# Second convolution of a GNN block: seven products at evaluation points in place of nine halved ones

**Profiler page.** How to read it: one execution, slowest core, us unless ns; L and a number is a source line. 1 busy time by engine, 2 the same in 40 slices (tenths; PEclk the granted TensorE clock), 3 DMA queues, 4 the chain that set the end, 5 groups by cost and what they waited for, 6 DMA issues and landing times.

```text
span 312.4 us, 5842 instructions
## 1 busy us (share of the span) xinstructions
PE 294.6 (94%) x2030; PEld 268.2 (86%) x2030; DVE 257.0 (82%) x621; ACT 179.8 (58%) x330; POOL 25.9 (8%) x36
## 2 busy tenths in 40 slices
PE   6978679899899999999999999999999999999985
PEld 6877668699898999889998999899988999899864
DVE  6699997998999898978897789969897888755362
ACT  1676493799339851895449751994269554530340
POOL 7200300400002000200020000200020000100000
PEclk9999999999999999999999999999999999999996
DMA  6990049276057303930095106730292001001101
GB/s 187 254 206 4 1 123 218 66 150 121 2 132 168 106 3 86 192 111 17 2 216 132 58 3 136 165 105 2 52 213 74 0 21 49 3 0 39 31 13 54
DMA packets 28320, 27.45 MB, mean 88 GB/s; under 512 B 2532, under 2 KB 19956, under 8 KB 28164
## 3 DMA queue, kind: packets, MB, share of 16 engines
q1 hardware_dynamic: 27272, 26.62, 36.7%
q0 software_dynamic: 160, 0.07, 0.5%
q10 hardware_dynamic: 860, 0.40, 0.4%
HBM read 22.88 MB, written 4.19 MB: 87 GB/s over the span
## 4 chain that ended last, share of the span: by engine, by line
PE 79%; issue 8%; DVE 5%; DMA 3%; ACT 2%; SPq 1%; POOL 1%; DVEq 0%; POOLq 0%
PE bank L1131 21%; PE bank L1133 21%; PE bank L1132 21%; PE bank L1243 4%; PE bank L1212 3%; PE bank L1186 2%; PE bank L1301 2%; SPq L278 1%; DMA place<-in_x 1%; DMA edge_m<-in_L_gnn_conv_w 1%; PE bank L1233 1%; PE bank L1353 1%; ACT x_norm L410 1%; POOL rstd L349 1%; PE bank L1310 1%
## 5 line engine op out<-in xcount | busy, mean ns | idle before, releaser
L1131 PE MATMUL bank<-a_hi,w_hi 128*128 128x248 f32 (+2 forms) x328 | 93.8, 286 | 6.2 <-DVE w_lo L872 3.6
L1133 PE MATMUL bank<-a_hi,w_lo 128*128 128x248 f32 (+2 forms) x328 | 91.1, 278 | 0.0
L1132 PE MATMUL bank<-a_lo,w_hi 128*128 128x248 f32 (+2 forms) x328 | 91.0, 278 | 0.0
L1131 PEld LDWEIGHTS bank<-a_hi,w_hi 128*128 128x128 f32 x328 | 61.9, 189 | 8.0 <-issue 5.2
L1132 PEld LDWEIGHTS bank<-a_lo,w_hi 128*128 128x128 f32 x328 | 62.0, 189 | 0.6
L1133 PEld LDWEIGHTS bank<-a_hi,w_lo 128*128 128x128 f32 x328 | 61.8, 188 | 0.0
L349 POOL TENSOR_TENSOR rstd<-var_eps,halves 128x8 f32<-128x8 f32 (+1 forms) x9 | 14.1, 1569 | 199.9 <-DVE var_eps L681 199.9
L1131 PE MATMUL bank<-h_hi,w_hi 128*128 128x512 f32 x64 | 27.2, 425 | 0.7 <-ACT h_hi L437 0.6
L485 ACT ACTIVATE nmp_hi<-bank 128x512 fp32r<-128x512 f32 x16 | 9.5, 592 | 28.7 <-PE bank L1243 28.7
L1132 PE MATMUL bank<-h_lo,w_hi 128*128 128x512 f32 x64 | 25.4, 396 | 0.0
L1133 PE MATMUL bank<-h_hi,w_lo 128*128 128x512 f32 x64 | 25.3, 396 | 0.0
(11 more groups left out here) (157 smaller groups left out, 662.0 us busy)
## 6 DMA issues: line engine op xcount, KB each, us to landing
adj_in<-in_adj SPq DMA_DIRECT2D x64, 256.0 KB, 6.2
place<-in_x SPq DMA_DIRECT2D x32, 64.0 KB, 2.4
out<-x_slot SPq DMA_DIRECT2D x32, 64.0 KB
out<-place SPq DMA_DIRECT2D x30, 64.0 KB
x_slot<-in_x SPq DMA_DIRECT2D x28, 64.0 KB, 2.3
place<-in_L_gnn_conv_w SPq DMA_DIRECT2D x1, 1088.0 KB, 7.7
place<-in_L_gnn_w_ih SPq DMA_DIRECT2D x1, 384.0 KB, 5.9
x_slot<-in_x ACTq DMA_DIRECT2D x4, 64.0 KB, 2.3
```

What stands on the lines that cost most here:

```text
L1131: pe.matmul(out, w_hi[:, mat, :], hi, start=start, stop=False)
L1132: pe.matmul(out, w_hi[:, mat, :], lo, start=False, stop=False)
L1133: final = pe.matmul(out, w_lo[:, mat, :], hi, start=False, stop=stop)
```

**Timings so far.**

| what | value |
|---|---|
| time, median of three runs | 313.8 us (313.05 to 315.37) |
| profiled execution, first to last instruction | 312.4 us |
| TensorE busy (PE) | 294.6 us, 94% |
| TensorE weight loads (PEld) | 268.2 us, 86% |
| VectorE busy (DVE) | 257.0 us, 82% |
| ScalarE busy (ACT) | 179.8 us, 58% |
| GpSimd busy (POOL) | 25.9 us, 8% |
| chain that ended last | PE 79%, of it 63% in `split_product`; issue 8%; DVE 5% |
| mean granted TensorE clock | 0.992 |

**Reference program.**

```python
h = jnp.maximum(_layernorm(x, axis=-1), 0.0)
# block, with this h as its x
xc = jnp.transpose(x, (0, 2, 1))
h = relu(_bn(_conv1d(xc, conv1_w, 0), ...))          # 1 tap
h = _bn(_conv1d(h, conv2_w, 8), ...)                 # 17 taps, 128 x 128 each
x_conv = jnp.transpose(relu(h + xc), (0, 2, 1))
s = x @ w_se.T + b_se
dist = sq[:, :, None] + sq[:, None, :] - 2.0 * einsum('bnd,bmd->bnm', s, s)
A = jnp.exp(-dist) * mask
x_nmp = einsum('bnm,bmd->bnd', A, relu(x @ w_msg.T + b_msg))
gi = concatenate([x_conv, x_nmp], -1) @ w_ih.T + b_ih
gh = x @ w_hh.T + b_hh
r, z = sigmoid(gi_r + gh_r), sigmoid(gi_z + gh_z)
n = tanh(gi_n + r * gh_n)
result = x_in + (1.0 - z) * n + z * x
```

**Patch.** The second convolution's products are taken at seven evaluation points (1/2, 1, -1, 2, -2, 0 and infinity) of the polynomial in the four phases: seven products of five matrices each, 35 in place of 41, every one over the 32 node blocks with no padding column. The operands at five of the points are computed from the phases on GpSimd (`points`: twelve instructions a batch, 4,352 elements a partition); for the first batch VectorE makes three of them. The matrices at the points are combined from the taps before their transposition, on VectorE and in part on GpSimd (`taps_at_two`, `taps_at_ends`), and are split into high and low parts out of PSUM. The results are put together on ScalarE (`first_out`) and VectorE (`conv_begun`, `diff_and_sum`, `conv_one`, `conv_two`, `conv_end`). In the diff below, removed lines that stand above in the kernel, and declarations, are left out.

```diff
+        COEFS = {"P1": -1 / 9, "M1": 1 / 3, "M1_neg": -1 / 3, "P2": 1 / 60, "M2": -1 / 36, "M2_neg": 1 / 36,
+                 "H0": 4 / 45, "H1": -8 / 45, "H2": 16 / 45, "H3": -32 / 45, "ZERO": 1 / 2, "INF": 1.0}
...
+        POINTS = ("H", "P1", "M1", "P2", "M2", "ZERO", "INF")
+        SHIFTS = (-2, -1, 0, 1, 2)
+        U_AT = {name: i for i, name in enumerate(POINTS[:5])}
+        PHASE = 5
+        OPERAND = {**U_AT, "ZERO": 5, "INF": 6}
+        SUM_AT, QUAD_AT, QUARTER_AT = 9, 11, 13
+        CONV1 = 0
+        FIRST_MAT = {name: 1 + i * len(SHIFTS) for i, name in enumerate(POINTS)}
+        HH = 1 + len(POINTS) * len(SHIFTS)
...
+        SLOT_OF = {"H": (B_CA, 0), "P1": (B_CB, 0), "M1": (B_CB, 1), "P2": (B_CA, 0), "M2": (B_CA, 1), "ZERO": (B_CB, 0),
+                   "INF": (B_CB, 1)}
...
+            x01, x23 = a1_f[:, PHASE:PHASE + 2], a1_f[:, PHASE + 2:PHASE + 4]
+            sums, quads, quarters = (a1_f[:, at:at + 2] for at in (SUM_AT, QUAD_AT, QUARTER_AT))
+            def far_points(t, done):
+                pool.tensor_scalar(quads, x23, 4.0, None, ALU.mult).then_inc(eval_tmp, 1)
+                pool.wait_ge(eval_tmp, done + 1)
+                pool.tensor_tensor(quads, x01, quads, ALU.add).then_inc(eval_tmp, 1)
+                pool.wait_ge(eval_tmp, done + 2)
+                pool.tensor_scalar(quads[:, 1], quads[:, 1], 2.0, None, ALU.mult).then_inc(eval_tmp, 1)
+                pool.wait_ge(eval_tmp, done + 3)
+                pool.tensor_tensor(a1_f[:, U_AT["P2"]], quads[:, 0], quads[:, 1], ALU.add).then_inc(far_ready, 1)
+                pool.tensor_tensor(a1_f[:, U_AT["M2"]], quads[:, 0], quads[:, 1], ALU.subtract).then_inc(far_ready, 1)
+            def near_points(t, done):
+                pool.tensor_tensor(sums, x01, x23, ALU.add).then_inc(eval_tmp, 1)
+                pool.tensor_scalar(quarters, x23, 0.25, None, ALU.mult).then_inc(eval_tmp, 1)
+                pool.wait_ge(eval_tmp, done + 2)
+                pool.tensor_tensor(quarters, x01, quarters, ALU.add).then_inc(eval_tmp, 1)
+                pool.tensor_tensor(a1_f[:, U_AT["P1"]], sums[:, 0], sums[:, 1], ALU.add).then_inc(near_ready, 1)
+                pool.tensor_tensor(a1_f[:, U_AT["M1"]], sums[:, 0], sums[:, 1], ALU.subtract).then_inc(near_ready, 1)
+                pool.wait_ge(eval_tmp, done + 3)
+                pool.tensor_scalar(quarters[:, 1], quarters[:, 1], 0.5, None, ALU.mult).then_inc(eval_tmp, 1)
+                pool.wait_ge(eval_tmp, done + 4)
+                pool.tensor_tensor(a1_f[:, U_AT["H"]], quarters[:, 0], quarters[:, 1], ALU.subtract).then_inc(near_ready, 1)
+            def points(t):
+                pool.wait_ge(a1f_ready, 2 * t + 2)
+                pool.wait_ge(a1lo_ready["near"], t)
+                pool.wait_ge(a1lo_ready["far"], t)
+                near_points(t, 7 * (t - 1) + 3)
+                far_points(t, 7 * (t - 1) + 7)
+            def taps_at_two():
+                pool.wait_ge(tap_t, 1)
+                pool.wait_ge(tap_ends, 3)
+                pool.wait_ge(tap_pad, 2)
+                pool.wait_ge(near_ready, 3)
+                pool.wait_ge(far_ready, 2)
+                pool.tensor_tensor(p_nat, t_next2[:, :, 1:3, :], t_here[:, :, 1:3, :], ALU.subtract).then_inc(tap_p, 1)
+                pool.wait_ge(tap_p, 1)
+                pool.tensor_scalar(p_nat[:, :, 0, :], p_nat[:, :, 0, :], 2.0, None, ALU.mult).then_inc(tap_p, 1)
+                pool.wait_ge(tap_p, 2)
+                pool.wait_ge(wT_done, splits_until("H1"))
+                pool.tensor_tensor(plus_two, p_nat[:, :, 1, :], p_nat[:, :, 0, :], ALU.add).then_inc(tap_two, 1)
+                pool.wait_ge(tap_two, 1)
+                pool.tensor_tensor(minus_two, p_nat[:, :, 1, :], p_nat[:, :, 0, :], ALU.subtract).then_inc(tap_two, 1)
+            def taps_at_ends():
+                pool.wait_ge(tap_q, 3)
+                for e in range(2):
+                    pool.tensor_tensor(ends_nat[:, 5 * e:5 * e + 5, :], q_nat[:, :, 2 + e, :], q_nat[:, :, e, :],
+                                       ALU.subtract).then_inc(tap_far, 1)
+            pool.wait_ge(a1f_ready, 2)
+            far_points(0, 0)
+            taps_at_two()
+            taps_at_ends()
+            norm_rstd(2, slice(0, PB))
             for t in range(1, NP):
...
+                points(t)
+                if t + 1 < NP:
+                    norm_rstd(t + 2, slice(0, PB))
...
+            def first_out(s, e):
+                act.wait_ge(product_done[("M1", "M2")[e]], s + 1)
+                act.wait_ge(coef_ready, 1)
+                wait(act, sum_ready[e], 2 * s)
+                act.activation(two_of(first_of[e][:, :]), slot(("P1", "P2")[e]), ACT.Identity,
+                               bias=(bn_shift[:, 1:2], zero_col[:, :])[e], scale=coef(("P1", "P2")[e])
+                               ).then_inc(first_ready[e], 1)
...
+            def near_points_first():
+                dve.wait_ge(a1f_ready, 2)
+                x01, x23 = a1_f[:, PHASE:PHASE + 2], a1_f[:, PHASE + 2:PHASE + 4]
+                sums, quarters = (a1_f[:, at:at + 2] for at in (SUM_AT, QUARTER_AT))
+                dve.tensor_tensor(sums, x01, x23, ALU.add).then_inc(near_tmp, 1)
+                dve.scalar_tensor_tensor(quarters, x23, 0.25, x01, ALU.mult, ALU.add).then_inc(near_tmp, 1)
+                dve.wait_ge(near_tmp, 1)
+                dve.tensor_tensor(a1_f[:, U_AT["P1"]], sums[:, 0], sums[:, 1], ALU.add).then_inc(near_ready, 1)
+                dve.tensor_tensor(a1_f[:, U_AT["M1"]], sums[:, 0], sums[:, 1], ALU.subtract).then_inc(near_ready, 1)
+                dve.wait_ge(near_tmp, 2)
+                dve.scalar_tensor_tensor(a1_f[:, U_AT["H"]], quarters[:, 1], -0.5, quarters[:, 0], ALU.mult, ALU.add
+                                         ).then_inc(near_ready, 1)
+            def a1_low(t, part):
+                dve.wait_ge(a1hi_ready[part], t + 1)
+                to, src = A1_PARTS[part]
+                dve.tensor_tensor(a1_lo[:, to], a1_f[:, src], a1_hi[:, to].bitcast(F32), ALU.subtract
+                                  ).then_inc(a1lo_ready[part], 1)
...
+            def conv_begun(s):
+                dve.wait_ge(product_done["H"], s + 1)
+                dve.wait_ge(hf_ready, 2 * s + 2)
                 wait(dve, convlo_ready, 2 * s)
                 wait(dve, convhi_ready, 2 * s)
...
+                if s == 0:
+                    dve.wait_ge(coef_ready, 1)
+                    dve.wait_ge(tap_t, 1)
+                    dve.wait_ge(tap_ends, 3)
+                hs = h_f[s % 2][:, :].rearrange("p (k r w) -> p r k w", k=2, r=4)
+                for r in range(4):
+                    dve.scalar_tensor_tensor(conv_phase(r), slot("H"), coef(f"H{r}"), hs[:, r], ALU.mult, ALU.add
+                                             ).then_inc(z_begun, 1)
+            def diff_and_sum(s, e):
+                minus = ("M1", "M2")[e]
+                dve.wait_ge(product_done[minus], s + 1)
+                dve.wait_ge(first_ready[e], s + 1)
+                wait(dve, (z_one, z_two)[e], (2, 4)[e] * s)
+                for i, name in enumerate((minus + "_neg", minus)):
+                    dve.scalar_tensor_tensor(two_of(diff_sum[e][:, i * VC:(i + 1) * VC]), slot(minus), coef(name),
+                                             two_of(first_of[e][:, :]), ALU.mult, ALU.add).then_inc(sum_ready[e], 1)
+            def conv_one(s):
+                dve.wait_ge(z_begun, 4 * (s + 1))
+                dve.wait_ge(sum_ready[0], 2 * (s + 1))
+                added = diff_sum[0].rearrange("p (e k w) -> p e k w", e=2, k=2)
+                for r in (0, 2):
+                    to = conv_f.rearrange("p (k r w) -> p r k w", k=2, r=4)[:, r:r + 2]
+                    dve.tensor_tensor(to, to, added, ALU.add).then_inc(z_one, 1)
+            def conv_two(s):
+                dve.wait_ge(z_one, 2 * (s + 1))
+                dve.wait_ge(sum_ready[1], 2 * (s + 1))
+                for r, (factor, i) in enumerate(((8.0, 0), (4.0, 1), (2.0, 0), (1.0, 1))):
+                    dve.scalar_tensor_tensor(conv_phase(r), two_of(diff_sum[1][:, i * VC:(i + 1) * VC]), factor,
+                                             conv_phase(r), ALU.mult, ALU.add).then_inc(z_two, 1)
+            def conv_end(s, name):
+                dve.wait_ge(product_done["INF"], s + 1)
+                dve.wait_ge(z_two, 4 * (s + 1))
+                to = conv_phase({"ZERO": 3, "INF": 0}[name])
+                dve.scalar_tensor_tensor(to, slot(name), coef(name), to, ALU.mult, ALU.add).then_inc(convf_ready, 1)
...
+            def taps_at_half():
+                dve.wait_ge(c2_in, 16)
+                dve.scalar_tensor_tensor(h_nat[:, 0:4, :], taps_nat[:, 0:13:4, :], -5.0, taps_nat[:, 2:15:4, :], ALU.mult,
+                                         ALU.add).then_inc(tap_h, 1)
+                dve.wait_ge(tap_ends, 1)
+                dve.wait_ge(tap_h, 1)
```

(187 more changed lines are left out.)

502 lines of the change are left out of this document (190 added, 312 removed).

**Estimate beforehand.** TensorE was taken to bound the kernel where the change acts. A saving of 14.7 us less 5.6 us of waits gave a gain of 9.1 us, so 304.7 us, predicted as 305 us, range 297 to 317 us.

**After the run.** Run time went up by 12.0%.

The changed kernel takes 351.81 us (median of four runs, 350.63 to 352.03) against 314.18 us: 1.120 times as long, 95% interval 1.116 to 1.124. The profiled execution spans 350.0 us.

A forecast was written before the change was run, and what follows sets the result against it.

The forecast's parts named there:

- TensorE's saving: Six matrices fewer a batch on TensorE: 2.10 us, to about 32.2 us; 14.7 us over seven batches after the first.
- VectorE's own program: VectorE's summing, splitting and assembly hardly change: about 7,200 to 6,400 elements a partition, in four instructions more.
- The first batch: Held by VectorE's and ScalarE's preparation of matrices more than by TensorE; VectorE's work about as before, transposes double; no gain counted.
- GpSimd's price: GpSimd's new work: 4,352 elements at 0.28 us per 128, about 9.5 us a batch, fitting into 32 us.
- The allowance for waits: GpSimd and VectorE hold each other up: 0.8 us a batch for waits that come back, 5.6 us in all.
- The way to the other side: Strongest case for slower: all 9.5 us stop VectorE; batch 38.5 us, about 343 us; slower by over 1%: 0.18.

**Why the prediction was wrong.**

The prediction was 305 us, about 9 us less than before; the kernel took 351.81 us, 37.6 us more.

**The main cause.** The change takes six matrices a batch off TensorE and puts elementwise work ahead of its products, sums of taps once and operands at the points in every batch. That work delayed the products by more than the matrices saved, and it held VectorE whether VectorE did it or GpSimd did it beside VectorE. With the sums of taps left out the kernel took 12.0 us less, with the points of batches 1 to 7 left out 20.8 us less, and with both left out 33.5 us less, 318.35 in place of 351.81 us, while the whole loss against the kernel before is 37.6 us. In that last kernel, moving batch 1's statistics ahead of the first assembly took off another 5.5 us.

**TensorE's saving: right.** The prediction took 0.35 us a matrix, 2.1 us a batch, from the distance of passes. Passes of the changed kernel lie as far apart at the same granted clock (0.34 us a matrix). Without points and sums of taps a batch took 32.9 us in place of 34.3: 1.4 of the 2.1 us come through. Of the rest, 0.5 us a batch is a wait of TensorE for a copy by ScalarE (`dist_lT`, 2.0 us over four batches), which the kernel before does not have. VectorE's own program was foreseen rightly too: without the points it is busy for 28.9 us a batch, before the change for 29.4.

**The first batch: the step that failed most.** The prediction held that VectorE had about as much to prepare as before and counted nothing. Batch 1's first convolution came at 71.8 us in place of 45.4, 26.5 us later. VectorE's sums of taps alone took 16.4 us (1.08, 1.07, 3.78, 4.19, 1.22, 0.81 and 4.23 us on the timeline), where the kernel before spent 7.8 us on its ten copies and differences of taps. And they changed their place: before, 5.2 of the 7.8 us lay between products; now all lie ahead of the second product, with GpSimd's sums of matrices beside them. With the sums of taps left out batch 1's first convolution came 13.7 us earlier; how much of that is their amount and how much their place was not told apart. TensorE was busy for 8.4 of the 20 us from 20 to 40.
**GpSimd's price: mis-sized.** The prediction took GpSimd's time for the points from a selection over 128 elements, 9.5 us a batch. A batch of points took 13.6 us. In batch 1 the whole of it stood in the chain that ended last, with the next batch's normalization queued behind it; without the points, batches 1 and 2 were 12.9 us shorter together.

**The allowance for waits: the right mechanism, far too small.** The prediction gave the two engines' mutual stops 0.8 us a batch. Without the points a later batch took 32.91 us, with them on GpSimd 34.42: 1.5 us a batch, and the whole saving is gone. In the first two batches with points they cost 7.8 and 5.1 us. How they act is seen on VectorE: its program is the same in both kernels, yet it was busy 265.7 us without the points and 285.0 us beside them. One stretch shows it instruction by instruction (VectorE's timeline of the changed kernel, then of the kernel without points):

```profile
228.67 2.38 DVE L892 SCALAR_TENSOR_TENSOR place<-place 128x256 f32<-128x256 f32 x4
230.98 2.37 DVE L848 TENSOR_TENSOR edge_m<-adj_T,edge_m 128x512 f32<-128x512 f32 x2
```

```profile
211.80 1.42 DVE L894 SCALAR_TENSOR_TENSOR place<-place 128x256 f32<-128x256 f32 x4
213.13 1.28 DVE L850 TENSOR_TENSOR edge_m<-adj_T,edge_m 128x512 f32<-128x512 f32 x2
```

The same six instructions take 2.1 us longer beside GpSimd, and they stand just ahead of the last step of the assembly, for which the gated unit's products wait. Over four such batches TensorE waited 4.6 us for the low part of that result with the points on GpSimd, and not at all without the points or before the change.

**The way to the other side: named, and only partly what happened.** As its strongest way to a slower kernel, the prediction had every microsecond of GpSimd's 9.5 stop VectorE: 38.5 us a batch and 343 us. VectorE was indeed held, but by 2.8 us a batch (19.3 us over seven), and a later batch took no longer than before the change. The loss sits in the first three batches, so that 343 us lies near the measured time by luck.

**The rival tried afterwards: that GpSimd is only too slow for it.** With the points on VectorE, in eight instructions, the kernel took 352.38 us, the same, and TensorE waited 7.4 us for VectorE over four later batches, where it had waited 4.6. The points were put at one place in VectorE's order; others were not tried. VectorE's busy time rose by 24.0 us; on GpSimd they had cost it 19.3 us. Handing these operands over relieved VectorE of a fifth of their price. Likewise, with GpSimd's share of the first batch given to VectorE the kernel took 349.86 us, 2 us less than the changed one and hardly clear of the spread of the runs.

**What stays open.** With points and sums of taps left out and the statistics moved, the kernel took 312.81 us, no less than before the change and 8 us over the forecast, and batch 1 was still 9.6 us late. The transposes are twice as many, the splits read them out of PSUM, and stretches of the first batch run at the lower granted clock; these were not told apart.

**What to carry to other kernels.**

When work leaves the engine that bounds a kernel, price what it turns into on the engine that is next in line, stage by stage: here VectorE was busy for 85% of a later batch and for 97% of the 20 us around the first products, and the work given to it, or beside it, came back as waits of TensorE. GpSimd was no free engine here beside a VectorE that works on operands in SBUF: compare VectorE's busy time with and without the work beside it before counting on relief. And one-time preparation is not small because it happens once: here the sums of taps ahead of the second product were worth 12.0 us of the whole kernel. Whether they would cost less between the products, where the kernel before has most of its own, no run shows.

**What the runs showed of the hardware.**

Two-input instructions on GpSimd took 0.73 us for 256 elements a partition and 1.29 us for 512, about 2.2 ns an element besides some 0.17 us. The Trainium skill, page "GPSIMD Engine Reference", section "3.1 Elementwise — side-by-side cycle accounting", gives 2.6 cycles an element for them at a clock of 1.2 GHz, which makes an estimate of 2.2 ns. The trace agrees. The Trainium skill, page "GPSIMD Engine Reference", section "4.1 Engine selection", calls one-input instructions roughly line-rate. Here a multiplication by a constant took 0.86 us for 256 elements, longer than the two-input addition, and the measurement decides.

An instruction of VectorE with two inputs in SBUF and one of GpSimd did not overlap: 1,280 elements took VectorE 4.19 us when GpSimd had begun 0.56 us earlier, ending 1.34 us after it, and 1.48 us with GpSimd idle. The other way round, GpSimd's multiplication of 512 elements took 4.63 us when VectorE's instruction of 3.78 us had begun 0.54 us earlier, ending 1.39 us after it, and 1.55 us in a later batch. The Trainium skill, page "SBUF — State Buffer", section "🔬 SBUF: two separate sides", describes an exclusive lock, held for the whole instruction by whichever starts first, between a GpSimd instruction that reads SBUF and a VectorE instruction with two inputs there. These rows agree.

VectorE's sum of 2,048 elements read with a distance of 17 elements took 3.8 us, with GpSimd's work beside it and with next to none: 1.85 ns an element, where the sum of 1,280 elements in runs of 128 adjacent ones took 1.16 ns each.
